# A two-layer graph kernel: an earlier place for the early adds, layer 2 by pairs, and matmuls that nobody reads

## What was changed

The adds of the early sums move from the end of an iteration of VectorE's loop to a place ahead of the layer's moments, in the same iteration. The pass of layer 2 goes by 32 pairs of tiles: its vector and scalar operations work on two tiles where one instruction can, three banks hold the sums, and the identity product brings in only the node half of `partial`, while VectorE adds the edge half. Behind the fold of each part of the matrix TensorE does three bf16 matmuls of 512 columns into a bank that nothing reads, and behind each pair of layer 2 four of them. The ring of the matrix has six parts where it had eight, rows of `x` and `h` are loaded by eight tiles where it was four, and `z` is stored by four where it was two.

```diff
+    QUARTERS = 6
     SIGNS = 6
+    IDLE1 = 3
+    IDLE2 = 2
...
-        A = pair("adj", [P, N])
-        space = sb("signs", [P, SIGNS * PW // 2])
+        big = sb("big", [P, QUARTERS * PW + SIGNS * PW // 2])
+        A = [big[:, i * PW:(i + 1) * PW] for i in range(QUARTERS)]
+        space = big[:, QUARTERS * PW:]
...
-        xg = pair("xg", [P, QUAD, F])
-        hg = pair("hg", [P, QUAD, F])
+        xg = pair("xg", [P, GROUP, F])
+        hg = pair("hg", [P, GROUP, F])
...
-        zq = pair("zq", [P, 2, 2 * F])
+        zq = pair("zq", [P, QUAD, 2 * F])
...
+        node = [blocks[:, 2 * v:2 * v + 2, :] for v in range(2)]
+        r2 = [blocks[:, 4 + 2 * v:6 + 2 * v, :] for v in range(2)]
+        pick_late = [blocks[:, 8 + 2 * v:10 + 2 * v, :] for v in range(2)]
+        pick_full = [blocks[:, 12 + 2 * v:14 + 2 * v, :] for v in range(2)]
+        pick_shared = [blocks[:, 16 + v, :] for v in range(2)]
...
-        acc1 = [bank[6][:, 0:F], bank[2][:, 0:F]]
+        acc1 = [bank[6][:, i * F:(i + 1) * F] for i in range(2)]
         sums2 = [bank[5], bank[7]]
+        pair_sums = [b[:, :].rearrange("p (i a f) -> p i a f", i=2, a=2) for b in bank[5:8]]
+        unread = bank[2]
...
                 for q in range(PARTS):
-                    need(sp, signed, (t - 2) * PARTS + q + 1)
-                    if t >= 2 and diag_part(t - 2) == q:
-                        need(sp, diag_read, t - 1)
-                    sp.dma_start(A[i][:, q * PW:(q + 1) * PW],
-                                 adj_groups[:, t // GROUP, t % GROUP, q * PW:(q + 1) * PW])\
-                        .then_inc(adj_landed[i][q], 16)
-            def row_loads(q):
-                i = q % 2
-                need(sp, var_ready, QUAD * (q - 1))
-                sp.dma_start(xg[i][:, :, :], x_quads[:, q // 2, q % 2, :, :]).then_inc(rows_landed[i], 16)
-                sp.dma_start(hg[i][:, :, :], h_quads[:, q // 2, q % 2, :, :]).then_inc(rows_landed[i], 16)
+                    n = t * PARTS + q
+                    old = n - QUARTERS
+                    need(sp, signed, old + 1)
+                    if old >= 0 and diag_part(old // PARTS) == old % PARTS:
+                        need(sp, diag_read, old // PARTS + 1)
+                    sp.dma_start(A[n % QUARTERS], adj_groups[:, t // GROUP, t % GROUP, q * PW:(q + 1) * PW])\
+                        .then_inc(adj_landed[n % QUARTERS], 16)
+            def row_loads(u):
+                i = u % 2
+                need(sp, var_ready, GROUP * (u - 1))
+                sp.dma_start(xg[i][:, :, :], x_groups[:, u, :, :]).then_inc(rows_landed[i], 16)
+                sp.dma_start(hg[i][:, :, :], h_groups[:, u, :, :]).then_inc(rows_landed[i], 16)
...
+                if t % GROUP == 6 and t // GROUP + 1 < TILES // GROUP:
+                    row_loads(t // GROUP + 1)
...
-                    need(pool, sums2_ready, 2 * (g - SRING + 1))
+                    need(pool, sums2_ready, g - SRING + 1)
                     z_gather(z_shared[:, s, :], g, SHARED, N, shared_gathered[s])
-                need(pool, sums2_ready, t - RING2 + 1)
+                need(pool, sums2_ready, (t - RING2) // 2 + 1)
                 z_gather(z_full[:, w, :], g, t % 2 * 2 + 1, N, full_gathered[w])
...
+            def unread_products(k):
+                for _ in range(k):
+                    nc.tensor.matmul(unread[:, :], ident_b[:, :], bit_of[:, 0:4, :], start=True, stop=True)
...
                 last.then_inc(folded, 1)
+                unread_products(IDLE1)
...
-                    last = nc.tensor.matmul(to, pick[lo:lo + LAST, SHARED, :], G[v][lo:lo + LAST, SHARED, :],
-                                            start=False, stop=True)
-                last.then_inc(acc_ready, 1)
+                    need(pe, even_shared, (g + 1) * i)
+                    nc.tensor.matmul(to, pick[lo:lo + LAST, SHARED, :], G[v][lo:lo + LAST, SHARED, :],
+                                     start=False, stop=True).then_inc(even_shared if i == 0 else acc_ready, 1)
...
-            def sums_of(t):
-                i, g = t % 2, t // 2
-                lo = i * LAST
-                need(pe, sums2_read, t - 1)
-                nc.tensor.matmul(sums2[i][:, 0:2 * F], ident[:, :], partial[:, t, :], start=True, stop=False)
-                need(pe, pick2_ready, t + 1)
-                need(pe, rows_scaled, t + 1)
-                if t >= JOBS:
-                    nc.tensor.matmul(sums2[i][:, 0:2 * F], pick_late[i], z_late[:, t - JOBS, :], start=False, stop=False)
-                nc.tensor.matmul(sums2[i][:, 0:2 * F], pick_shared[g % 2][lo:lo + LAST, :],
-                                 z_shared[lo:lo + LAST, g % SRING, :], start=False, stop=False)
-                nc.tensor.matmul(sums2[i][:, 0:2 * F], pick_full[i], z_full[:, t % RING2, :],
-                                 start=False, stop=True).then_inc(sums2_ready, 1)
+            def sums_of(g):
+                v, to = g % 2, pair_sums[g % 3]
+                need(pe, edge_step, g - 2)
+                need(pe, pick2_ready, g + 1)
+                need(pe, rows_scaled, g + 1)
+                for i in range(2):
+                    t, lo = 2 * g + i, i * LAST
+                    nc.tensor.matmul(to[:, i, 0, :], ident[:, :], partial[:, t, 0:F], start=True, stop=True)
+                    need(pe, even_shared2, (g + 1) * i)
+                    shared = nc.tensor.matmul(to[:, i, :, :], pick_shared[v][lo:lo + LAST, :],
+                                              z_shared[lo:lo + LAST, g % SRING, :], start=False, stop=False,
+                                              skip_group_check=True)
+                    if i == 0:
+                        shared.then_inc(even_shared2, 1)
+                    if t >= JOBS:
+                        nc.tensor.matmul(to[:, i, :, :], pick_late[v][:, i, :], z_late[:, t - JOBS, :],
+                                         start=False, stop=False, skip_group_check=True)
+                    last = nc.tensor.matmul(to[:, i, :, :], pick_full[v][:, i, :], z_full[:, t % RING2, :],
+                                            start=False, stop=True, skip_group_check=True)
+                last.then_inc(sums2_ready, 1)
+                unread_products(2 * IDLE2)
             pe.wait_ge(own_ready, TILES)
             pe.wait_ge(first_added, JOBS)
-            for t in range(TILES):
-                sums_of(t)
-                if t == 1:
+            pe.wait_ge(var_ready, TILES)
+            for g in range(PAIRS):
+                sums_of(g)
...
-            def z_store(g):
-                need(act, z_ready, 2 * (g + 1))
-                act.dma_start(z_pairs[:, g // 4, g % 4, :, :], zq[g % 2][:, :, :]).then_inc(z_landed[g % 2], 16)
+            def z_store(q):
+                need(act, z_ready, QUAD * (q + 1))
+                act.dma_start(z_quads[:, q // 2, q % 2, :, :], zq[q % 2][:, :, :]).then_inc(z_landed[q % 2], 16)
...
+            def rows_by_value(g):
+                need(act, shared_gathered[g % SRING], (g // SRING + 1) * 16)
+                rows = z_shared[:, g % SRING, F:2 * F]
+                nc.scalar.activation(rows, rows, ACT.Copy, scale=vals[:, g, SHARED:BLOCKS])
+                for t in (2 * g, 2 * g + 1):
+                    b = t % 2 * 2
+                    if t >= JOBS:
+                        need(act, late_gathered[t - JOBS], 16)
+                        rows = z_late[:, t - JOBS, F:2 * F]
+                        nc.scalar.activation(rows, rows, ACT.Copy, scale=vals[:, g, b:b + 1])
+                    need(act, full_gathered[t % RING2], (t // RING2 + 1) * 16)
+                    rows = z_full[:, t % RING2, F:2 * F]
+                    last = nc.scalar.activation(rows, rows, ACT.Copy, scale=vals[:, g, b + 1:b + 2])
+                last.then_inc(rows_scaled, 1)
+            def above_zero(g):
+                need(act, sums2_ready, g + 1)
+                need(act, norm2_step, g - 1)
+                nc.scalar.activation(node[g % 2], pair_sums[g % 3][:, :, 0, :], ACT.Relu).then_inc(node_ready, 1)
+            def deviation2(g):
+                v = g % 2
+                need(act, var2_ready, g + 1)
+                nc.scalar.activation(std2[v][:, :, :], mv2[v][:, :, 1:2], ACT.Sqrt, bias=eps[:, :]).then_inc(std2_ready, 1)
...
                     entries(n)
+                for k in jobs_of(n - 3):
+                    first_add(k)
                 if 3 <= n < TILES + 3:
                     moments(n - 3)
...
                     diagonal(n + 1)
-                for k in jobs_of(n - 3):
-                    first_add(k)
...
+            def picks(g):
+                v = g % 2
+                need(dve, sums2_ready, g - 1)
+                one_hot(pick_shared[v], g, SHARED)
+                for i in range(2):
+                    if 2 * g + i >= JOBS:
+                        one_hot(pick_late[v][:, i, :], g, 2 * i)
+                    last = one_hot(pick_full[v][:, i, :], g, 2 * i + 1)
```

(174 more changed lines are left out.)

21 lines of the change are left out of this document (11 added, 10 removed).

## The program it belongs to

```python
def layer0(x, adj, h):
    return 0.9 * (adj @ x) + 0.1 * h

def layer1(f, adj, wn, bn, we, be):
    pos, neg = (adj > 0), (adj < 0)
    node = concat([pos @ f, neg @ f], axis=1) @ wn + bn
    edge = (adj @ f) @ we + be
    return relu(node) + edge

x = layernorm(x + layer0(x, adj, h))
x = layernorm(x + layer1(x, adj, wn, bn, we, be))
```

## Where the time went without the edit

| | before |
|---|---|
| median of three runs | 1076.95 us |
| the profiled execution: own time, span | 1070.37 us, 1068.6 us |
| TensorE busy; weight loads | 851.1 us (80%); 572.9 us |
| VectorE, ScalarE, GpSimd busy | 569.4, 625.7, 488.2 us |
| mean granted TensorE clock of the core | 0.726 |
| read from HBM, over the span | 308.69 MB, 301 GB/s |
| first product of layer 2's pass | 864.6 us |

### One profiled run, no edit

The page is one execution under the profiler, slowest core; times in us unless marked ns, Lnnn a source line. Parts: engine busy times, 40 slices in busy tenths (PEclk is TensorE's granted clock), DMA queues, the critical chain, the costliest instruction groups (busy, mean ns, idle before and its releaser), DMA issues.

```text
span 1068.6 us, 17886 instructions
## 1 busy us (share of the span) xinstructions
PE 851.1 (80%) x5699; PEld 572.9 (54%) x5699; DVE 569.4 (53%) x2982; ACT 625.7 (59%) x802; POOL 488.2 (46%) x510
## 2 busy tenths in 40 slices
PE   2878887888788888878777768777877659999997
PEld 1546665656565556655554545454545425555554
DVE  2355666565656665655545554446455554343445
ACT  4877767777778777776655665556555113222334
POOL 2444344444444344454455544544454475444442
PEclk9687877888869778875867877767766655555569
DMA  9999999999999999999988999888881132222222
GB/s 336 408 410 392 406 404 380 404 408 405 412 409 408 408 408 410 407 408 401 375 337 319 353 318 321 321 313 321 307 301 31 48 93 71 63 61 66 62 64 69
DMA packets 73264, 316.24 MB, mean 296 GB/s; under 512 B 17032, under 2 KB 25948, under 8 KB 40400
## 3 DMA queue, kind: packets, MB, share of 16 engines
q1 hardware_dynamic: 50928, 281.89, 67.6%
q0 software_dynamic: 17920, 25.31, 8.4%
q10 hardware_dynamic: 4320, 7.87, 2.0%
HBM read 308.69 MB, written 12.58 MB: 301 GB/s over the span
## 4 chain that ended last, share of the span: by engine, by line
PE 49%; DMA 20%; DVE 18%; issue 6%; ACT 5%; POOL 1%; SPq 1%; POOLq 0%; ACTq 0%; DVEq 0%
PE bank L457 12%; DMA adj<-in_adj 11%; DMA vals<-in_adj,at 7%; PE bank L556 6%; PE bank L558 6%; PE bank L551 5%; PE bank L515 4%; ACT signs L642 4%; PE bank L496 4%; PE bank L483 3%; PE bank L497 3%; DVE keys L788 2%; PE bank L508 2%; PE bank L477 2%; DVE pick L855 2%
## 5 line engine op out<-in xcount | busy, mean ns | idle before, releaser
L642 ACT ACTIVATE signs<-adj 128x2048 bf16<-128x2048 f32 x256 | 485.1, 1901 | 59.0 <-DMA adj<-in_adj 54.6
L457 PE MATMUL bank<-signs,bit_of 128*128 128x256 bf16 x2048 | 343.6, 330 | 67.4 <-ACT signs L642 67.1
L388 POOL DMA_INDIRECT vals<-in_adj,at x160 | 160.5, 1003 | 402.5 <-DVE at L848 349.5
L457 PEld LDWEIGHTS bank<-signs,bit_of 128*128 128x128 bf16 x2048 | 236.0, 119 | 158.1 <-ACT signs L642 84.7
L398 POOL DMA_INDIRECT gathered<-in_x,col x160 | 160.3, 1002 | 49.9 <-issue 47.1
L404 POOL DMA_INDIRECT signs<-z_rows,col x110 | 110.1, 1001 | 94.5 <-PE bank L558 69.8
L648 ACT ACTIVATE discard<-bank 128x512 bf16<-128x512 f32 x64 | 38.0, 593 | 177.3 <-DVE keys L788 176.8
L788 DVE MAX8 keys<-bank 128x8 f32<-128x256 f32 x128 | 48.7, 423 | 136.1 <-PE bank L457 136.1
L515 PE MATMUL bank<-z_first,pick_first 128*128 128x256 f32 x100 | 51.0, 665 | 62.6 <-DVE partial L910 62.6
L716 ACT ACTIVATE adj<-bank 128x128 f32<-128x128 f32 x64 | 17.8, 278 | 128.5 <-PE bank L558 128.5
L982 DVE TENSOR_SCALAR adj<-row_no,rec 128x128 f32<-128x128 f32 x110 | 27.4, 289 | 106.1 <-PE bank L558 106.1
(11 more groups left out here) (130 smaller groups left out, 1191.3 us busy)
## 6 DMA issues: line engine op xcount, KB each, us to landing
adj<-in_adj SPq DMA_DIRECT2D x256, 1024.0 KB, 12.2
z_rows<-zq ACTq DMA_DIRECT2D x30, 256.0 KB, 7.8
xg<-in_x SPq DMA_DIRECT2D x16, 256.0 KB, 12.8
hg<-in_L_gnn_h SPq DMA_DIRECT2D x16, 256.0 KB, 15.2
out<-partial SPq DMA_DIRECT2D x16, 256.0 KB
vals<-in_adj,at POOLq DMA_INDIRECT x160
gathered<-in_x,col POOLq DMA_INDIRECT x160, 6.1
signs<-z_rows,col POOLq DMA_INDIRECT x110, 2.8
```

Of the source, the lines that this page charges most:

```text
L388: gp.indirect_dma_start(out=vals[:, g, b:b + 1], out_offset=None, in_=adj_values, in_offset=bass.IndirectOffsetOnAxis(ap=at[v][:, b:b + 1] ...
L457: last = nc.tensor.matmul(words[i][:, hf * WORDS:(hf + 1) * WORDS], bit_of[:, j, :], sg[n % SIGNS][:, k * WORDS:(k + 1) * WORDS], start=False,
L642: nc.scalar.activation(sg[n % SIGNS][:, :], A[i][:, q * PW:(q + 1) * PW], ACT.Sign, scale=LIFT).then_inc(signed, 1)
```

## On the chip

Faster: a run takes 8.5% less time than it did.

The changed kernel takes 982.99 us (median of four runs, 979.25 to 992.5) against 1076.13 us before: a ratio of 0.9149 with a 95% interval of 0.908 to 0.9218, some 93 us less. The forecast was 967 us, between 925 and 1010. The profiled execution took 981.73 us with a span of 980.0 us and a mean granted clock of 0.948, where it was 0.726.

A forecast was written before the change was run, and what follows sets the result against it. It took reads to bound the kernel until about 500 us, then a TensorE-VectorE loop in layer 1, and TensorE at half clock in layer 2. 1077 - 58 (layer 1) - 52 (layer 2) = 967 us, 8 in 10 between 925 and 1010.

The forecast's parts named there:

- Layer 2, forecast 52 us less: Pass of layer 2: 145 us in place of 197, TensorE at the full clock beside GpSimd's gathers, so 52 us less.
- the forecast's sum: Layer 2, per pair at full clock: two half and four whole products, 2.6 us, plus four unread ones, about 0.9 us.
- The early adds: Layer 1, iterations with early sums: TensorE's wait for the add goes, about 25 iterations times 2.56 us, 64 us.
- 58 us for layer 1, by the limit of the reads: Layer 1 from about 500 us: reads at 407 instead of 316 GB/s cap the gain at 69 us; 58 taken.
- give back about what the products cost: Layer 1: sixteen folds take 3.62 us at half clock; if unread products raise the clock, savings about equal their cost.
- The shorter ring: Layer 1: the matrix's shorter ring is the reason given for taking 58 us as the gain there.
- The rival, 1,220 us with the clock at half: Layer 1: clock stays half, unread products add 5.4 us per tile, layer 2 not shortened; chance of slower 0.05.

## Afterwards

### Why the prediction was right, and which of its steps missed

- **The main cause.** The change is faster by 93 us because TensorE got its full clock in the pass of layer 2, and because in layer 1 TensorE no longer waits for the adds of the early sums. Without the four unread products behind each pair the kernel took 1021.5 us, 0.9504 of the kernel before in place of 0.9149, so about 38 us more; the granted clock of the profiled pass was then 0.50, where the change has 1.00 (880 to 930 us). With the adds put back at the end of the iteration the kernel took 1029.2 us, 0.9621 of the kernel before, so about 51 us more.
- **Layer 2, forecast 52 us less, measured 55.5 us less.** The step was right: it put the pass at 145 us, with TensorE at the full clock and GpSimd's gathers beside it. From its first product the pass took 134.8 us where it had taken 197.5. From the first product with gathered rows, which leaves out a wait that only moved ahead of the pass, it took 133.0 in place of 188.5. TensorE and GpSimd are both full there, at 3.8 us per pair; the forecast's sum had 3.5. About 38 of the 55.5 us are the unread products' and the rest, by subtraction, the pairs': at the half clock a pair took 5.4 us in place of 6.3.
- **The clock itself.** Products of 256 float32 columns took 634 ns in the median of the pass before and 379 ns after, at granted clocks of 0.50 and 1.00, which are 1.2 and 2.4 GHz. The Trainium skill, TensorE: Matmul & The Clock Gate, section What's actually happening, says of the two levels that "the default state is throttled, and activity releases the throttle". The traces agree that there are these two levels, and that the pass with the unread products has the higher one. But the busy share of a profile does not tell which is on: in the pass before TensorE was busy for 140 of 140 us (880 to 1020 us) at 0.50, and so it was for 50 of 50 us in the pass by pairs without unread products.
- **The early adds, forecast as 64 us of waiting that goes** (25 iterations of 2.56 us). The wait did go. Take the stretch of layer 1 from the search for keys in iteration 41, the first that waits for early sums, to that in iteration 63, the last: TensorE's 57 us of waiting for the adds in it are not there any more. But moving the adds alone, in the kernel before, made the kernel only 28 us faster (1042.9 us) and that stretch 23 us shorter (314.5 us where it was 337.7): ScalarE then waited 64.4 us over the kernel for gathered rows, where it had waited 10.6. The sum took the wait to be worth its whole length, up to the rate of the reads.
- **The step that failed: 58 us for layer 1, by the limit of the reads.** Layer 1 came out 34 us shorter, 24 less than forecast; the range was wide enough to hold that. It was to run near 407 GB/s, but the stretch with early sums took 294.4 us at 352 GB/s. The next wait was not for the reads but ScalarE's: it stood 64.7 us for the gathered rows of the early sums (10.6 us before), with the signs of the next part of the matrix behind them. With that scaling left out, the wait and the work together, the same stretch took 268.6 us at 386 GB/s and the kernel 958.2 us, 9 us below the forecast. In this stretch of the changed kernel such a gather takes 6.3 us in the median to land, in layer 2, without the loads of the matrix, 2.8 us. The Trainium skill, DMA: Bandwidth & Descriptors, section Issuing engines are not separate DMA queues, says that transfers started by different engines run on the same 16 DMA engines and interleave. The two medians agree with it, but no run here shows that the loads are what makes the gather slow.
- **A second miss: the unread products of layer 1 "give back about what the products cost".** Without them the kernel took 1000.7 us, 0.9347 of the kernel before in place of 0.9149, so they are worth some 21 us. In the stretch with early sums they act only together with the early add: with the adds put back and the unread products kept it took 340.4 us, as long as the 337.7 us before; with the early add alone 314.5 us; with the whole change but these products 310.8 us; with the whole change 294.4 us.
- **The shorter ring, for which the forecast took 58 us for layer 1 and not the whole wait of 64.** It cost more than these 6 us. In the changed kernel iteration 41 comes 10 us later, and six parts in place of eight, put alone into the kernel before, made iteration 41 come 22 us later and the kernel 1.5% slower (1090.2 us). These 10 us and the 26 us by which the stretch with early sums is longer than without ScalarE's scaling more than cover the 24 us that layer 1 lacks.
- **The rival, 1,220 us with the clock at half.** It did not come: the mean clock rose from 0.726 to 0.948. With all its unread products TensorE was busy for 820.2 us of the kernel, against 851.1 us before; the trace lacks 104 of the 896 unread products, at their mean of 0.29 us at most 30 us more.

What stays open is how much the larger loads and stores add, which were not tried by themselves, and why the ring of six alone put iteration 41 off by 22 us and the changed kernel by only 10. Some 6 of these 12 us go with the unread products of layer 1, without which it is 16. Which property of the unread products brings the higher clock (their type, their width or their number) was not tried either.

### What to carry to other kernels

A wait that stands on the chain is worth what lies between it and the next wait, not its own length. Here 57 us of waiting gave 23 us alone, because ScalarE's wait for gathered rows came in its place, and 43 us together with the rest of the change, above all the unread products. Price such a removal by looking for the engine whose program puts a long transfer in front of work that others need, and check a shorter buffer ring as a cost of its own. Where TensorE is full at the half clock, try a few unread products before rewriting its work, and look for the granted clock and not the busy share.

### What the runs showed of the hardware that was not expected

TensorE can be busy for the whole of a long stretch at the lower clock: 50.00 of 50 us at 0.50 in the pass by pairs without unread products. With four more bf16 products of 512 columns behind every pair the same pass ran at 1.00, so a pair with more instructions, 16 in place of 12, took 3.8 us in place of 5.4.
